# Waits between GpSimd's scatters: landings in blocks while sorting, one scatter a page in the expert stage

## The edit

In the sorting GpSimd waits, behind the sixth and the eleventh scatter of each pair, until all scatters of the pair so far have landed, before it goes on. In the page stage the first scatter of a group waits for the result as before; each of the three others now also waits until ScalarE has finished the SiLU of a later page, one page further for each scatter (never further than the last page).

```diff
                         in_=payload[q % PAYLOADS][:, t, :], in_offset=None)\
                         .then_inc(scattered[q % PAYLOADS], 16)
+                    if t in (5, 10):
+                        pool.wait_ge(scattered[q % PAYLOADS], 16 * (TILES * (q // PAYLOADS) + t + 1))
 
             for q in range(PAIRS):
                 scatter(q)
...
                 if k == 0:
                     pool.wait_ge(result_ready, g + 1)
+                else:
+                    pool.wait_ge(silu_done, min(PAGES, BY * (g + 2) + k + 1))
                 pool.indirect_dma_start(
                     out=results, out_offset=bass.IndirectOffsetOnAxis(
```

## What the kernel has to compute

```python
x = x + conv_ref(ln_c(x), ...)                 # two 2x3 convolutions of signs, batch norms, relu
t = to_tokens(x)                               # 16,384 tokens of 64 channels
logits = einsum('bsd,de->bse', ln_t(t), gate_w) + gate_b
top_probs, top_idx = top_k(softmax(logits), 2) # then normalised to a sum of 1
hidden = silu(einsum(x, w1)) * einsum(x, w2)   # per expert, 64 -> 128
t = t + sum over the two experts of weight * einsum(hidden, w3)
```

## The kernel as it stood

| what | value |
|---|---|
| median of 3 runs | 603.4 us (602.54 to 603.9) |
| the profiled execution's own time | 605.73 us |
| its span | 604.0 us |
| TensorE busy | 486.8 us (81%) |
| VectorE busy | 452.1 us (75%) |
| ScalarE busy | 382.2 us (63%) |
| GpSimd busy | 280.2 us (46%) |
| scatters of the sorting (L410) | 128, mean 1005 ns, 86.4 to 267.5 us |
| scatters of the results (L422) | 147, mean 990 ns, from 292.7 us |
| chain that ended last | TensorE 48%, VectorE 24%, GpSimd 11% (L410: 10%) |

### One profiled run, no edit

One profiled execution on the slowest core, in us unless ns is written; L12 is line 12 of the kernel. 1 busy time (PEld: TensorE's weight loads), 2 busy tenths in 40 slices (PEclk: granted clock), 3 DMA queues, 4 the chain that ended last, 5 costly groups with the idle time before them and its releaser, 6 DMA issues.

```text
span 604.0 us, 13344 instructions
## 1 busy us (share of the span) xinstructions
PE 486.8 (81%) x4169; PEld 428.9 (71%) x4169; DVE 452.1 (75%) x1220; ACT 382.2 (63%) x877; POOL 280.2 (46%) x378
## 2 busy tenths in 40 slices
PE   4788898987976622008999999999999999999981
PEld 3466677775764511008999999899999989899881
DVE  6335677878778877705888888888888888888881
ACT  4564664765654301206888888888788878888870
POOL 3000027557667777750345544445444544455353
PEclk9787886978978766557999999999999999999996
DMA  7931002011000000025112223232422324230202
GB/s 287 293 76 36 10 31 65 22 58 65 23 29 25 28 30 29 23 52 121 28 41 47 54 50 88 53 109 56 120 54 47 116 51 123 53 104 15 84 10 104
DMA packets 58849, 40.90 MB, mean 68 GB/s; under 512 B 46451, under 2 KB 50766, under 8 KB 58272
## 3 DMA queue, kind: packets, MB, share of 16 engines
q1 hardware_dynamic: 48832, 24.61, 16.4%
q0 software_dynamic: 8800, 8.94, 4.7%
q10 hardware_dynamic: 1152, 6.50, 2.7%
HBM read 21.46 MB, written 19.19 MB: 67 GB/s over the span
## 4 chain that ended last, share of the span: by engine, by line
PE 48%; DVE 24%; POOL 11%; issue 8%; ACT 6%; DMA 2%; POOLq 0%; DVEq 0%; SPq 0%
POOL pages L410 10%; PE up L822 7%; PE up L676 6%; PE up L824 6%; PE lines L852 4%; DVE hidden L1325 4%; DVE xs_lo L1314 4%; ACT xc L588 4%; PE small L692 3%; PE turn L838 3%; DVE hidden L1330 3%; PE small L803 3%; PE up L651 3%; PE turn L704 3%; PE up L662 2%
## 5 line engine op out<-in xcount | busy, mean ns | idle before, releaser
L422 POOL DMA_INDIRECT results<-result,page_in x147 | 145.6, 990 | 181.7 <-DVE result L1344 146.8
L410 POOL DMA_INDIRECT pages<-payload,slot_int x128 | 128.6, 1005 | 124.7 <-DVE slot_int L1238 87.6
L822 PE MATMUL up<-up_w,xs_hi 128*128 x588 | 158.3, 304 | 2.2 <-DVE xs_lo L1314 2.2
L824 PE MATMUL up<-up_w,xs_lo 128*128 x588 | 144.7, 281 | 0.0
L588 ACT ACTIVATE xc<-up 128x512 f32<-128x512 f32 x147 | 90.0, 613 | 51.9 <-PE up L824 51.0
L822 PEld LDWEIGHTS up<-up_w,xs_hi 128*128 128x128 f32 x588 | 111.9, 190 | 6.4 <-issue 2.8
L824 PEld LDWEIGHTS up<-up_w,xs_lo 128*128 128x128 f32 x588 | 112.3, 191 | 0.0
L1325 DVE SCALAR_TENSOR_TENSOR hidden<-up,page_in,xc 128x128 f32<-128x128 f32 x196 | 59.3, 344 | 30.9 <-ACT xc L588 30.1
L1335 DVE TENSOR_TENSOR hidden_lo<-turn,hidden_hi 128x512 f16<-128x512 f32 x98 | 67.0, 683 | 0.0
L601 ACT ACTIVATE hidden_hi<-turn 128x512 f16<-128x512 f32 x98 | 61.7, 629 | 0.0
L838 PE MATMUL turn<-ident,hidden 128*128 128x128 f32 x392 | 58.9, 273 | 1.1 <-DVE up_raw L1351 1.1
(11 more groups left out here) (214 smaller groups left out, 981.2 us busy)
## 6 DMA issues: line engine op xcount, KB each, us to landing
pages<-up_w ACTq DMA_DIRECT2D x4, 1332.0 KB, 10.0
page_in<-pages SPq DMA_DIRECT2D x36, 144.0 KB
page_in<-pages SPq DMA_DIRECT2D x36, 128.0 KB
x_in<-in_x SPq DMA_DIRECT2D x8, 512.0 KB, 3.4
x_in<-results SPq DMA_DIRECT2D x7, 512.0 KB, 5.0
out<-up_raw SPq DMA_DIRECT2D x6, 512.0 KB, 3.7
results<-result,page_in POOLq DMA_INDIRECT x147, 2.2
up_raw<-in_L_ffn_w SPq DMA_DIRECT2D x4, 512.0 KB, 17.0
```

Source lines behind the costliest of these rows:

```text
L410: pool.indirect_dma_start(out=pages, out_offset=bass.IndirectOffsetOnAxis(ap=slot_int[q % PAYLOADS][:, t:t + 1], axis=0), in_=payload[q % ...
L422: pool.indirect_dma_start(out=results, out_offset=bass.IndirectOffsetOnAxis(ap=page_in[g % LOADS][:, k, D + AT_TOKEN:D + AT_TOKEN + 1].bit ...
L822: pe.matmul(target, xs_hi[g % 2][:, k * P:(k + 1) * P], weights[:, bass.ds(e * 2, 2 * HID)], start=True, stop=False)
L824: last = pe.matmul(target, xs_lo[g % 2][:, k * P:(k + 1) * P], weights[:, bass.ds(e * 2, 2 * HID)], start=False, stop=True)
```

## A guess before measuring

From the fifth pair on, GpSimd's back-to-back scatters were taken to bound the sorting and delay the page stage as a whole. 603.4 + 13.1 - 1.4 + 0.4 = 615.5 us, range 610 to 620.

## Timing with the edit

Change in run time: +2.0%.

| | before | after |
|---|---|---|
| median | 604.0 us (602.54 to 605.99, 8 runs) | 616.38 us (614.05 to 617.64, 8 runs) |
| ratio | | 1.0201, 95% interval 1.018 to 1.0222 |
| profiled execution: own time, span | 605.73 us, 604.0 us | 616.81 us, 615.0 us |

The kernel became slower by 2.0%, some 12.1 us by the ratio. The two profiled executions differ by 11.0 us of span; the one of before was among the slower of its runs, so the profile shows about a microsecond less than the times.

What follows compares the result with a forecast made beforehand.

Steps and rivals of the forecast that it cites:

- 13.1 - 1.4 + 0.4 us: Eight waits in the sorting's last four pairs, less time that may come back there, plus the page stage's very end.
- The price of one wait: Sorting: the next scatter starts after about 2.9 us, not 1.26, so one new wait loses 1.64 us.
- a further 0.71 us to begin the next scatter: Sorting: what a waiting engine needs after the 2.19 us landing, as at 181.97 us in the profile before.
- The waits in the first four pairs: Sorting: two waits a pair, 3.3 us, taken up by the 3.54 us of idle time, so no cost.
- The one to two microseconds that "may come back": Sorting: saved if waits fall on the one or two scatters that ran long beside VectorE's weight work.
- The term of 1.4 us: Sorting: the amount subtracted in the sum for waits falling on long scatters, from a range of one to two us.
- The page stage: No change expected within it, as engines and buffers have room; some 0.4 us added at its very end.
- the forecast mechanism: Page stage's end: two scatters of the third group from the end wait for the last pages, some 0.4 us.
- add no work: Page stage: the new waits give GpSimd no work; it was busy for 139.6 of 297 us.
- The other side: Page stage: spreading scatters returns over 8 us, a wait costs 0.9 us; about 601 us; chance of over 0.2% faster 0.06.

## Review

### Why the prediction was right

Forecast were 615.5 us, in a range of 610 to 620, by the sum 13.1 - 1.4 + 0.4 us over the kernel before; measured were 616.38, some 12.1 us more by the ratio of the runs (1.0201). The direction and the mechanism hold. Of the terms three were mis-sized and one was missing; that the forecast 12.1 us and the measured 12.1 us agree is luck, because these errors nearly cancel.

- **The main cause** lies in the sorting, where GpSimd issues 16 indirect DMAs (scatters) for each of eight pairs of images. In the last four pairs the start of the page stage hangs on these scatters, and there GpSimd now stands still eight times until a scatter has landed, that is, until its data has been moved; the first page load leaves 9.57 us later. With the waits in the last four pairs alone the kernel took 614.79 us against 604.97, by the ratio 9.7 us more. With all of the sorting's waits, and the page stage as before, it took 614.33 against 604.17, by the ratio 10.6 us more. With the same landings waited for two scatters later, when they are already there, it took 603.99 us, the same as before (604.17).
- **The price of one wait** was forecast as 1.64 us: the landing's 2.19 us and "a further 0.71 us to begin the next scatter", less the usual 1.26 from scatter to scatter. The step that failed is the 0.71: it was read off a start behind VectorE's slots (the places in the list that the scatters write to), and behind a landing the restart takes 0.26 us. From the scatter that is waited for to the next it is 2.46 us, so a wait costs 1.2 us. Eight make some 9.6 us (the trace has 9.65 from the fifth pair's first scatter to the last), not 13.1.
- **The waits in the first four pairs** were to vanish in GpSimd's idle time of 3.54 us ahead of the next pair. The reserve was over-read: 0.75 us of the 3.54 lie behind the slots, so 2.8 us were free, less than the 3.3 us at which the prediction priced a pair's two waits; only because a wait costs 1.2 us and not 1.64 could it suffice. In the trace with those waits alone it does, with 0.60 us to spare, but the timed runs of that kernel are by the ratio 1.8 us slower (606.21 against 604.17), which no term of the sum had. In the trace of the whole change some landings took longer (waits of 2.09, 2.25 and 3.30 us in place of 1.50), the reserve was used up, and the fifth pair began 1.29 us after its slots in place of 0.75. How much of the 1.8 us this makes is open.
- **The one to two microseconds that "may come back"**, if waits fell on the scatters that run long beside VectorE's weight work, did not: the two still took 2.92 and 1.97 us, now as the fourteenth and fifteenth of the seventh pair, where no wait stands. The term of 1.4 us was a hope about where the waits would fall.
- **The page stage** was forecast at 0.4 us, at its end. With the scatter a page alone the kernel took 606.2 us against 604.17, by the ratio some 1.4 us more. 0.65 us of it are the forecast mechanism, which the trace shows: GpSimd is still at the group before when the last group but one has its result, and takes it up 1.43 us later in place of 0.78. The rest is open, since the page stage's length varies by as much between kernels that share its code. That the new waits "add no work" did not hold either: the scatters of the results took 1047 ns in the mean in place of 990, some 8 us of GpSimd's time in all. Whether a part of the open rest comes from this is not shown.
- **The other side**, in which bunches of four scatters disturb the page stage and spreading them gives 8 us back, is refuted: spread out alone they made the kernel slower (606.2 us against 604.17), and TensorE is busy for 289.0 us in 297.4 after the change and for 289.1 in 297.0 before it.

### What to carry to other kernels

Before a wait goes into a stream of DMAs, ask whether the issuing engine has idle time behind it: eight such waits cost some 1.8 us where GpSimd went on to wait for slots anyway, and 9.7 us, 1.2 us each, where the next stage hung on them. Count as idle time only what lies ahead of the release, not the restart behind it. If a landing must be known, wait for it some issues later, with a semaphore of its own: two scatters later it cost nothing here. A restart time read behind one kind of releaser should not be added to the latency of another kind; the chain around a wait of the same form, if the kernel has one, is the better row.

### What the runs showed of the hardware that was not expected

GpSimd began its next scatter 0.26 us after the landing that it waited for, no later than the 0.30 us between scatters that wait for nothing; but 0.75 us after VectorE's slots (0.71 of them stand as "issue" in the chain), and some 0.78 us after VectorE's result. Why these differ was not tried.

A scatter's landing is not a constant: twelve of the sixteen waits in the trace after the change left GpSimd idle for 1.48 to 1.53 us, three in the second to fourth pair for 2.09, 2.25 and 3.30 us, and one in the sixth pair for 1.72. What delays a landing was not tried.

A scatter's own row is not a constant either: with the waits for ScalarE the scatters of the results took 1047 ns in the mean, without them 990 to 992, and many of those that waited took 1.13 us. Why was not tried.
